# Loads of x moved among SyncE's last fetches, one more early chunk of the epilogue, and four scales on POOL, in a relational graph layer

## The chip, the cores and the metric

The kernel runs on one core of a Trainium2 chip. The time is the device time of one execution in microseconds (us), and the number that counts is the median of several runs. Engines are called TensorE (PE in the profile), VectorE (DVE), ScalarE (ACT), GpSimd (POOL) and SyncE (SP); SPq and ACTq are the DMA queues' own instructions on SyncE and ScalarE.

## The reference

```python
h = jnp.maximum(_layernorm(x, axis=-1), 0.0)        # x: 12500 nodes x 64
W = jnp.einsum('rb,bio->rio', comp, basis)          # 64 relations, 64x64 each
msg = h[src] * edge_weight                          # 200000 edges, dst sorted
s = segment_sum(msg, edge_type * N + dst).reshape(R, N, -1)
y = relu(jnp.einsum('rni,rio->no', s, W) + bias) + relu(h @ res_w.T + res_b)
y = (y - mean(y, 0)) * rsqrt(var(y, 0) + 1e-5) * gamma + beta
out = x + y
```

The statistics of the batch norm go over all 12500 nodes, so nothing of the output can be scaled before every edge has been added.

## The kernel before

**Stages.** Up to about 690 us the kernel normalises x, multiplies every node with the matrices of all 64 relations and stores the products as a table of 800,000 rows of 64 floats in DRAM (`z_table`). Then come the edges, sorted by destination, 128 to a tile. The first 512 tiles (the head, with few destination nodes) are summed by relation into the tile `zst` (in SBUF) and multiplied by the relations' matrices at the end of each of six parts: the "relations" items, line 1271. The other 1051 tiles each fetch 128 rows of the table, by row number, and are added up by a matmul with a one-hot matrix that DVE builds (line 1009, matmul line 1248). Four such tiles are a unit; DVE adds a unit's PSUM result to the accumulator `acc` two units later (line 991).

**Who fetches.** A list `sums`, made once by a formula and not by measured times, holds the order of the 1051 tiles with the head's items between them; all engines walk it. The last "relations" item of the last head part comes with tile 854. POOL fetches 1022 of the tiles, each with one indirect DMA (line 555) into a ring of NY = 36 places, each place free again when the tile 36 of its own earlier is multiplied. ScalarE fetches 9 tiles, row by row. SyncE fetches 20 tiles, row by row: tiles 63, 111, ... 831, 887, 943, 991 and 1039, one in about 50. Its row fetch is `fetch` (lines 388 to 394): for every 32 rows a load of 32 registers (line 392), then per row a register move and a DMA of 256 bytes (line 394). It has three buffers (in the tile `wp`), so for tile j it waits until its own tile j - 3 has been multiplied. DVE builds one-hots up to NOH = 20 tiles ahead.

**SyncE's order.** After the stores of the table SyncE loads the matrices and the first head rows, fetches its 20 tiles, and then:

```python
                e.wait_ge(s_rel, NHK)          # all six relation products done: zst is free
            table_landed(e)
            e.dma_start(xoflat[:, 0:whole // P * F]..., x[0:whole, :]...)   # line 490, 3 MB into zst
            e.dma_start(to, rows)                                            # line 493, 53 KB
            for n in range(NEPI):
                e.wait_ge(s_oc, n + 1)
                e.dma_start(rows, frm)                                       # line 498, out
```

The semaphore s_rel goes up by one when TensorE has done the last product of a part. DVE waits for the same semaphore before it adds that part to `acc` (line 1050). `xoflat` is the same memory as `zst`.

**The epilogue.** The nodes are cut into NEPI = 13 chunks, twelve of 1024 nodes (512 columns, two halves of the partitions) and one of 212. For a chunk TensorE adds the two halves of `acc` (`sum_halves`, line 1206), ScalarE adds the bias and applies relu (line 655), DVE adds the residual branch (line 927) and takes the statistics (line 929, `moments`). Chunks whose nodes no later edge reaches are done among the last tiles: DONE gives the groups of edges after which 9 and 11 chunks are complete, and TensorE does chunk n after tile `epi_after[n]`; DVE does its part 21 tiles later in its own order. The last two chunks, 11 and 12, come behind all tiles. Then the statistics are combined (lines 1061 to 1077), ScalarE scales the 13 chunks in place (line 728), TensorE transposes each (line 1088), DVE adds x (line 1082) and SyncE stores it (line 498).

Of the kernel before, what the change touches and what calls it, by code (L numbers as in the profile page):

```python
# [9 lines left out]
ALU = mybir.AluOpType  # L10
ACT = mybir.ActivationFunctionType
# [36 lines left out]
WIN = max(WINS)  # L48


DONE, DONE_STEP = ((176, 9), (187, 11)), 5


REGS = 32
SP_EVERY, SP_FIRST, NSP = 50, 58, 3
ACT_BATCH, ACT_REST, ACT_EPI, ACT_TILES, NACT = 14, 64, 10, 9, 3
ACT_LATE = 30


def rgcn_kernel(nc, x, src, dst, etype, weight, basis, comp, bias, res_w, res_b, gamma, beta, out):  # L60
# [31 lines left out]
    def window(u):  # L92
# [14 lines left out]
    EPI_EARLY = done_from[-1]  # L107
    epi_after = [unit_end[done_unit[k]] + (n + 1) * DONE_STEP
                 for k in range(len(DONE)) for n in range(done_from[k + 1] - done_from[k])]
    assert epi_after == sorted(epi_after) and epi_after[-1] + NOH + 1 < NZT  # L110


    epi_run = [2 * w // P for w in epi_width]
# [64 lines left out]
    with ExitStack() as ctx:  # L178
# [3 lines left out]
        def sem(name):  # L182
            return ctx.enter_context(nc.semaphore(name))
# [20 lines left out]
        def rest(size):  # L204
# [115 lines left out]
        s_g = {k: sem(f"s_g_{k}") for k in  # L320
               ("ld", "fix", "me", "zero", "clr", "bcast", "row", "idx", "y", "mul", "mm", "sum", "add", "back", "tp", "tc", "go")}

        s_e1, s_eh, s_ey, s_bst, s_st, s_sc, s_o, s_oc, s_out = (
            sem(n) for n in ("s_e1", "s_eh", "s_ey", "s_bst", "s_st", "s_sc", "s_o", "s_oc", "s_out"))
        s_cols = sem("s_cols")
        AHEAD = 2
        jobs = [("comp",), ("resw",)] + [("w", n) for n in range(F // CLS)]
# [79 lines left out]
        @block.sync  # L407
        def _(e):
            xv = x[0:(NT - 1) * P, :].rearrange("(t p) f -> p t f", p=P)
            for c in range(NLN):  # L410
                t0, t1 = c * LNT, min((c + 1) * LNT, NT - 1)
                e.dma_start(xr[:, t0:t1, :], xv[:, t0:t1, :]).then_inc(s_x[c], 16)
            e.wait_ge(s_pad, 1)
            e.dma_start(xr[0:LAST, NT - 1, :], x[(NT - 1) * P:N, :]).then_inc(s_x[NLN - 1], 16)

            e.wait_ge(s_pad, 2)
            for arr, to in ((dst, dst_i), (src, src_i), (etype, ety_i), (weight, wgt_f)):
                g1 = EH + GA * GE
                e.dma_start(to[0:GA, 0, :], arr[EH:g1].rearrange("(g n) -> g n", n=GE)).then_inc(s_zin, 16)
                e.dma_start(to[0:64, 1, :], arr[g1:g1 + 64 * GE].rearrange("(g n) -> g n", n=GE)).then_inc(s_zin, 16)  # L420
                e.dma_start(to[64:GB - 1, 1, :], arr[g1 + 64 * GE:(NG - 1) * GE].rearrange("(g n) -> g n", n=GE)).then_inc(s_zin, 16)
                e.dma_start(to[GB - 1:GB, 1, 0:LE], arr[E - LE:E].rearrange("(g n) -> g n", n=LE)).then_inc(s_zin, 16)
                if arr is not weight:
                    for a, b in ((LE, UT * P), (UT * P, GE)):
                        e.dma_start(to[GB - 1:GB, 1, a:b], arr[E - (b - a):E].rearrange("(g n) -> g n", n=b - a)).then_inc(s_zin, 16)

            def store_head(b):
                e.wait_ge(s_hg[b % NRING], 16 * HB * (b // NRING + 1))
                e.dma_start(hd[b, :, :], ring[:, b % NRING, :, :].rearrange("p i f -> p (i f)")).then_inc(s_hst[b % NRING], 16)

            stored = 0
            for n, (t, h) in enumerate(STORES):
                if n == 0:
                    e.wait_ge(s_wcopy, 2 * F // CLS)
                    e.dma_start(wd[:, :], wcopy.rearrange("p r f -> p (r f)")).then_inc(s_wd, 16)
                while stored < head_due(n):
                    store_head(stored)
                    stored += 1
                e.wait_ge(s_ez, evac_done_of_store(n))
                rows = LAST if t == NT - 1 else P  # L440
                e.dma_start(zview[t * P:t * P + rows, h * ZT * BANK:(h + 1) * ZT * BANK],
                            zst[0:rows, n % NZS, :, :].rearrange("p k n -> p (k n)")).then_inc(s_zst[n % NZS], 16)
            for b in range(stored, NHB):
                store_head(b)
            flag = fast_path_flag(e)
            with e.If(flag < 1):
                e.wait_ge(s_me, len(METAS))
                head_stored(e)
                whole = E // P
                for arr, to in ((src, idx_all), (dst, rel_all[:, :].bitcast(I32)), (etype, acc_i), (weight, wgt_all)):  # L450
                    e.dma_start(to[:, 0:whole], arr[0:whole * P].rearrange("(t p) -> p t", p=P),
                                allow_slow_non_contiguous=True).then_inc(s_g["ld"], 16)
                    e.dma_start(to[0:E - whole * P, whole:whole + 1], arr[whole * P:E].rearrange("(p t) -> p t", t=1)).then_inc(s_g["ld"], 16)
                    if arr is not weight:
                        e.dma_start(to[E - whole * P:P, whole:whole + 1],
                                    arr[whole * P:whole * P + P - (E - whole * P)].rearrange("(p t) -> p t", t=1)).then_inc(s_g["ld"], 16)
                e.wait_ge(s_g["zero"], 1)
                av = accd[:, :].rearrange("(p t) f -> p (t f)", p=P)
                width = ROWS // P * F
                cuts = list(range(0, width, 2048)) + [width]  # L460
                for a, b in zip(cuts, cuts[1:]):
                    e.dma_start(av[:, a:b], zflat[:, 0:b - a]).then_inc(s_g["clr"], 16)
                e.wait_ge(s_g["add"], 16 * NTILES)
                e.wait_ge(s_g["clr"], 16 * (len(cuts) - 1))
                e.dma_start(xo, accd[0:NT * P, :].rearrange("(t p) f -> p t f", p=P)).then_inc(s_g["back"], 16)
                e.wait_ge(s_sum, 1)
            with e.Else():
                e.wait_ge(s_ez, emptied[s_ez])
                e.wait_ge(s_wd, 16)
                e.dma_start(wf.rearrange("p r f -> p (r f)"), wd[:, :]).then_inc(s_wf, 16)  # L470
                head_stored(e)
                for b in range(2):
                    e.dma_start(hs[:, b, :, :].rearrange("p i f -> p (i f)"), hd[b, :, :]).then_inc(s_hld[b], 16)
                table_landed(e)
                e.wait_ge(s_met, 3)
                regs = [e.alloc_register(f"sp_row{k}") for k in range(REGS)]
                for j, t in enumerate(tiles_of_queue["sp"]):
                    if j >= NSP:
                        e.wait_ge(s_agg, tiles_of_queue["sp"][j - NSP] + 1)
                    for r in range(P):  # L480
                        fetch(e, regs, t, r, sp_rows[:, j % NSP, :], s_sp[j % NSP])
                e.wait_ge(s_rel, NHK)

            table_landed(e)
            def in_runs(rows, n):
                n0, n1, run = n * EPI, min((n + 1) * EPI, N), epi_run[n]
                return rows[n0:n1, :].rearrange("(i j) f -> i (j f)", j=run), xoflat[0:(n1 - n0) // run, n0 // P * F:(n0 // P + run) * F]

            whole, run = (NEPI - 1) * EPI, epi_run[0]
            e.dma_start(xoflat[:, 0:whole // P * F].rearrange("p (c r) -> p c r", c=NEPI - 1),  # L490
                        x[0:whole, :].rearrange("(c i j) f -> i c (j f)", c=NEPI - 1, j=run)).then_inc(s_xre, 16)
            rows, to = in_runs(x, NEPI - 1)
            e.dma_start(to, rows).then_inc(s_xre, 16)

            for n in range(NEPI):
                rows, frm = in_runs(out, n)
                e.wait_ge(s_oc, n + 1)
                e.dma_start(rows, frm).then_inc(s_out, 16)
            e.wait_ge(s_out, 16 * NEPI)

        @block.gpsimd
        def _(e):
# [46 lines left out]
            with e.Else():  # L549
                e.wait_ge(s_me, len(METAS))  # L550
                for q, t in enumerate(pool_tiles):
                    col = seq[t][0]
                    if q >= NY:
                        e.wait_ge(s_agg, pool_tiles[q - NY] + 1)
                    e.indirect_dma_start(out=ys[:, q % NY, :], out_offset=None, in_=table[:, :],  # L555
                                         in_offset=bass.IndirectOffsetOnAxis(ap=idx_all[:, col:col + 1], axis=0)
                                         ).then_inc(s_y[q % NY], 16)

        @block.scalar
        def _(e):  # L560
# [163 lines left out]
            e.activation(bmv[:, 4:5], bmv[:, 3:4], ACT.Sqrt).then_inc(s_st, 1)  # L724
            e.wait_ge(s_st, 9)
            for n, w in enumerate(epi_width):
                y = acc[:, n * EPI:n * EPI + w]
                e.activation(y, y, ACT.Identity, scale=bmv[:, 6:7], bias=bmv[:, 8:9]).then_inc(s_sc, 1)

        @block.vector  # L730
        def _(e):
# [245 lines left out]
            with e.Else():  # L977
# [25 lines left out]
                for kind, t, *_ in sums:  # L1003
                    if kind == "tile":
# [5 lines left out]
                                        ALU.is_equal, ALU.mult).then_inc(s_oh, 1)  # L1010
                        if k == size - 1 and u >= LAG:
                            add_up(u - LAG)
                        if t - NOH - 1 in epi_after:
                            moments(epi_after.index(t - NOH - 1))
                    elif kind == "centre":
                        b = t
                        rows = hs[:, b % 2, :, :]
# [57 lines left out]
            e.tensor_tensor(bmv[:, 7:8], bmv[:, 0:1], bmv[:, 6:7], ALU.mult).then_inc(s_st, 1)  # L1075
            e.wait_ge(s_st, 8)
            e.tensor_tensor(bmv[:, 8:9], cols[:, 3:4], bmv[:, 7:8], ALU.subtract).then_inc(s_st, 1)
            e.wait_ge(s_xre, 32)
            for n, w in enumerate(epi_width):
                t0, k = 8 * n, w // P * 2  # L1080
                e.wait_ge(s_o, n + 1)
# [4 lines left out]
        def _(e):  # L1086
# [193 lines left out]
            e.matmul(mps[:, 0, 0:2], lhsT=wmean[:, :], rhs=halves[:, :], start=True, stop=True)  # L1280
            e.matmul(mps[:, 0, 2:3], lhsT=wdiff[:, :], rhs=halves[:, 0:1], start=True, stop=True).then_inc(s_st, 1)
            for n, w in enumerate(epi_width):
                e.wait_ge(s_sc, n + 1)
                if n >= NZB:
                    e.wait_ge(s_oc, n - NZB + 1)
                for q in range(w // P):
# [27 lines left out]
```

## Time and profile before

| | us |
|---|---|
| median of 3 runs | 1996.33 (1993.78 to 1997.77) |
| profiled execution, reported time | 1995.22 |
| its span | 1993.3 |
| PE busy | 1613.3 (81%) |
| DVE busy | 921.8 (46%) |
| ACT busy | 927.5 (47%) |
| POOL busy | 1480.3 (74%) |
| mean granted TensorE clock | 0.724 |

The span is the time from the first to the last instruction on the core; the reported time holds 1.9 us more. Busy shares are means over all stages. DMA-issuing and register instructions are not counted as busy, so SyncE has no share at all and its work must be read from its own rows. The times of rows are microseconds from the span's start.

### The profile page before, as it was taken

How to read it: one execution, taken by the hardware profiler on the slowest of the kernel's cores; microseconds unless marked ns; L12 is line 12 of the kernel's file. 1: busy time of each engine (PE TensorE's matmuls, PEld its weight loads, DVE VectorE, ACT ScalarE, POOL GpSimd, SP SyncE). 2: the span in 40 equal slices, each digit the busy share in tenths (PEclk: the TensorE clock that was granted, in tenths of full speed). 3: DMA queues.
4: the chain of work that ended last, by engine and by line, in shares of the span. 5: the costliest groups of instructions: out<-in, count | busy, mean ns of one | idle time of the engine just before them, and what ended most of it. 6: DMA issues, size and time to landing. Idle time of an engine off the chain costs nothing. (4 is left out here: it accounts for less than half of the span.)

```text
span 1993.3 us, 36246 instructions
## 1 busy us (share of the span) xinstructions
PE 1613.3 (81%) x6504; PEld 822.6 (41%) x6553; DVE 921.8 (46%) x3200; ACT 927.5 (47%) x2171; POOL 1480.3 (74%) x1548
## 2 busy tenths in 40 slices
PE   4599999999999858988878798898888989845443
PEld 4243444433333335655544453453444444422222
DVE  6631111311100057888846683783856748424223
ACT  4587777777777465555524442452424424000002
POOL 6777777777777677777777777777777777777773
PEclk9999999999999655555566558558667575856556
DMA  9599999999999512222211221221221211111114
GB/s 190 203 401 404 406 405 399 406 404 404 405 398 404 185 44 49 50 54 49 55 39 38 49 49 33 44 55 33 44 44 38 49 31 41 29 27 28 28 28 140
DMA packets 121905, 308.05 MB, mean 155 GB/s; under 512 B 51100, under 2 KB 51319, under 8 KB 96358
## 3 DMA queue, kind: packets, MB, share of 16 engines
q1 hardware_dynamic: 59822, 236.64, 30.4%
q0 software_dynamic: 49088, 50.36, 11.8%
q10 hardware_dynamic: 12768, 18.71, 3.4%
q14 instruction: 169, 1.38, 0.2%
q8 instruction: 58, 0.95, 0.2%
HBM read 79.75 MB, written 225.83 MB: 153 GB/s over the span
## 5 line engine op out<-in xcount | busy, mean ns | idle before, releaser
L555 POOL DMA_INDIRECT shared<-z_table,idx_all x1022 | 982.2, 961 | 319.6 <-issue 241.0
L528 POOL DMA_INDIRECT acc<-in_x,idx_all x512 | 496.0, 969 | 162.9 <-issue 155.7
L1132 PE MATMUL zps<-wp,res 128*128 128x512 bf16 x2303 | 527.1, 383 | 39.3 <-ACT zst L578 27.9
L578 ACT ACTIVATE zst<-zps 128x512 f32<-128x512 f32 (+1 forms) x784 | 411.6, 602 | 150.6 <-DMA z_table<-zst 127.6
L1132 PEld LDWEIGHTS zps<-wp,res 128*128 128x128 bf16 x2352 | 219.5, 98 | 341.4 <-ACT zst L578 100.4
L1262 PE MATMUL mps<-res 128*128 128x160 f32 (+4 forms) x684 | 352.2, 619 | 9.1 <-issue 7.1
L700 ACT ACTIVATE res<-res,hw 128x64 f32<-128x64 f32 x512 | 176.3, 344 | 302.7 <-DVE hw L1035 128.2
L1009 DVE TENSOR_SCALAR shared<-iota,rel_all,wgt_all 128x36 f32<-128x36 f32 (+10 forms) x1051 | 314.1, 325 | 1.0 <-issue 0.7
L1248 PE MATMUL aps<-shared 128*64 128x36 f32 (+10 forms) x1030 | 191.7, 315 | 126.2 <-DVE shared L1009 54.5
L1248 PE MATMUL zps<-shared 128*64 128x36 f32 (+10 forms) x1014 | 187.8, 315 | 94.2 <-DMA shared<-z_table,idx_all 39.2
L1248 PEld LDWEIGHTS aps<-shared 128*64 128x64 f32 x1030 | 125.5, 192 | 302.2 <-issue 200.4
L1248 PEld LDWEIGHTS zps<-shared 128*64 128x64 f32 x1014 | 125.3, 193 | 265.3 <-issue 182.0
L803 DVE SCALAR_TENSOR_TENSOR shared<-zps,res 128x512 f32<-128x512 f32 (+1 forms) x25 | 17.0, 679 | 402.3 <-ACT res L607 402.3
L1262 PEld LDWEIGHTS mps<-res 128*128 128x128 f32 x684 | 170.7, 309 | 43.0 <-issue 7.9
L1271 PE MATMUL zps<-zst,res 128*64 128x256 f32 x384 | 179.5, 607 | 0.0
L1262 PE MATMUL zps<-res 128*128 128x160 f32 (+4 forms) x340 | 174.5, 615 | 0.3 <-issue 0.3
L1040 DVE TENSOR_SCALAR res<-iota,rel_all 128x160 f32<-128x160 f32 (+4 forms) x512 | 171.6, 336 | 0.2 <-issue 0.2
L701 ACT ACTIVATE res<-res,hw 128x64 f32<-128x64 f32 x512 | 170.2, 332 | 0.0
L1001 DVE TENSOR_TENSOR zst<-zst,mps 128x160 f32 (+4 forms) x342 | 124.8, 365 | 83.5 <-PE mps L1262 78.2
L661 ACT ACTIVATE zst<-ones 128x2048 f32<-128x2048 f32 x24 | 43.8, 1895 | 152.6 <-PE zps L1271 152.6
L1020 DVE TENSOR_REDUCE hm<-res 128x8 f32<-128x512 f32 x64 | 43.9, 685 | 103.4 <-DMA res<-head_rows 94.6
L1262 PEld LDWEIGHTS zps<-res 128*128 128x128 f32 x340 | 84.6, 308 | 16.7 <-issue 0.4
(152 smaller groups left out, 881.7 us busy)
## 6 DMA issues: line engine op xcount, KB each, us to landing
z_table<-zst SPq DMA_DIRECT2D x194, 1024.0 KB, 9.7
wp<-z_table SPq DMA_DIRECT2D x2560, 0.2 KB
wp<-z_table ACTq DMA_DIRECT2D x1152, 0.2 KB
head_rows<-acc SPq DMA_DIRECT2D x64, 256.0 KB, 9.9
shared<-z_table,idx_all POOLq DMA_INDIRECT x1022, 2.5
res<-head_rows ACTq DMA_DIRECT2D x62, 256.0 KB
acc<-in_x,idx_all POOLq DMA_INDIRECT x512
zst<-in_x SPq DMA_DIRECT2D x1, 3072.0 KB
```

Source lines behind the costliest of these rows:

```text
L528: e.indirect_dma_start(out=ring[:, b % NRING, i, :], out_offset=None, in_=x, in_offset=bass.IndirectOffsetOnAxis(ap=idx_all[:, t:t + 1], a ...
L555: e.indirect_dma_start(out=ys[:, q % NY, :], out_offset=None, in_=table[:, :], in_offset=bass.IndirectOffsetOnAxis(ap=idx_all[:, col:col + ...
L578: e.activation(to, frm, ACT.Copy).then_inc(s_ez, 1)
L700: e.activation(ab[:, t % NABS, 0, :], hs[:, n % 2, i, :], ACT.Identity, scale=hw[:, n % 2, i, 0:1])
L701: e.activation(ab[:, t % NABS, 1, :], hs[:, n % 2, i, :], ACT.Identity, scale=hw[:, n % 2, i, 1:2]).then_inc(s_hab, 1)
L1001: e.tensor_tensor(win, win, head_psum(t)[:, 0:w], ALU.add).then_inc(s_hadd, 1)
L1009: e.tensor_scalar(oh[:, t % NOH, 0:w], iota[:, 0:w], rel_all[:, col:col + 1], wgt_all[:, col:col + 1], ALU.is_equal, ALU.mult).then_inc(s_ ...
L1040: e.tensor_scalar(hoh[:, t % NHOH, 0:w], iota[:, 0:w], rel_all[:, t:t + 1], None, ALU.is_equal).then_inc(s_hoh, 1)
L1132: last = e.matmul(to, lhsT=stationary(px, pw), rhs=moving(px, pw), start=(a == 0), stop=(a == 2))
L1248: e.matmul(unit_psum(u)[h:h + F, 0:w], lhsT=rows, rhs=oh[:, t % NOH, 0:w], start=(k < 2), stop=(k >= size - 2)).then_inc(s_agg, 1)
L1262: e.matmul(head_psum(t)[:, 0:w], lhsT=ab[:, t % NABS, :, :].rearrange("p a f -> p (a f)"), rhs=hoh[:, t % NHOH, 0:w], start=True, stop=Tru ...
L1271: last = e.matmul(zps[0:F, NZB - 1, 0:SUM_NODES], lhsT=wf[:, q, :], rhs=by_relation[:, q, :], start=(q == 0), stop=(q == HALF - 1))
```

## The change

SyncE's wait for s_rel and the loads of x move into the loop over its 20 tiles. X_WITH = 4: the wait stands in front of the fourth tile from the end (the 17th, tile 887), and from there on one load of a chunk of x (13 in all, 12 of 256 KB and one of 53 KB) follows every 32 fetched rows. DONE gets a third entry, so chunk 11 is complete after unit 259, TensorE does its halves after tile 1044, and DVE's part of it comes at tile 1050, the last (the earlier ones stay at 21 tiles later). POOL waits, after its last gather, for the statistics and scales chunks 3, 6, 9 and 12; ScalarE scales the other nine. TensorE waits for the one or the other.

```diff
-DONE, DONE_STEP = ((176, 9), (187, 11)), 5
+DONE, DONE_STEP = ((176, 9), (187, 11), (194, 12)), 5
+POOL_SCALES = (3, 6, 9, 12)
+X_WITH = 4
...
+    moments_at = [min(t + NOH + 1, NZT - 1) for t in epi_after]
...
+            def load_x(n):
+                rows, to = in_runs(x, n)
+                e.dma_start(to, rows).then_inc(s_xre, 16)
...
+                loaded = 0
                 for j, t in enumerate(tiles_of_queue["sp"]):
                     if j >= NSP:
                         e.wait_ge(s_agg, tiles_of_queue["sp"][j - NSP] + 1)
+                    if j == len(tiles_of_queue["sp"]) - X_WITH:
+                        e.wait_ge(s_rel, NHK)
                     for r in range(P):
                         fetch(e, regs, t, r, sp_rows[:, j % NSP, :], s_sp[j % NSP])
-                e.wait_ge(s_rel, NHK)
-
-            table_landed(e)
-            whole, run = (NEPI - 1) * EPI, epi_run[0]
-            e.dma_start(xoflat[:, 0:whole // P * F].rearrange("p (c r) -> p c r", c=NEPI - 1),
-                        x[0:whole, :].rearrange("(c i j) f -> i c (j f)", c=NEPI - 1, j=run)).then_inc(s_xre, 16)
-            rows, to = in_runs(x, NEPI - 1)
-            e.dma_start(to, rows).then_inc(s_xre, 16)
+                        if j >= len(tiles_of_queue["sp"]) - X_WITH and r % REGS == REGS - 1 and loaded < NEPI:
+                            load_x(loaded)
+                            loaded += 1
...
+            e.wait_ge(s_st, 9)
+            for n in POOL_SCALES:
+                y = acc[:, n * EPI:n * EPI + epi_width[n]]
+                e.tensor_scalar(y, y, bmv[:, 6:7], bmv[:, 8:9], ALU.mult, ALU.add).then_inc(s_scp, 1)
...
             for n, w in enumerate(epi_width):
-                y = acc[:, n * EPI:n * EPI + w]
-                e.activation(y, y, ACT.Identity, scale=bmv[:, 6:7], bias=bmv[:, 8:9]).then_inc(s_sc, 1)
+                if n not in POOL_SCALES:
+                    y = acc[:, n * EPI:n * EPI + w]
+                    e.activation(y, y, ACT.Identity, scale=bmv[:, 6:7], bias=bmv[:, 8:9]).then_inc(s_sc, 1)
...
-                        if t - NOH - 1 in epi_after:
-                            moments(epi_after.index(t - NOH - 1))
+                        if t in moments_at:
+                            moments(moments_at.index(t))
...
-            e.wait_ge(s_xre, 32)
+            e.wait_ge(s_xre, 16 * NEPI)
...
-                e.wait_ge(s_sc, n + 1)
+                pools = sum(k <= n for k in POOL_SCALES)
+                if n in POOL_SCALES:
+                    e.wait_ge(s_scp, pools)
+                else:
+                    e.wait_ge(s_sc, n + 1 - pools)
```

## Rows read from the trace of the kernel before

**Rows 1.** The page, part 1: busy us, share of span, instructions.

```profile
PE 1613.3 (81%) x6504; PEld 822.6 (41%) x6553; DVE 921.8 (46%) x3200; ACT 927.5 (47%) x2171; POOL 1480.3 (74%) x1548
```

**Rows 2.** Timeline of SP: start us, us, engine, line, operation, out<-in, count.

```profile
694.92 1262.04 SPq L394 DMA_DIRECT2D wp<-z_table  x2560
1957.32 0.42 SPq L490 DMA_DIRECT2D zst<-in_x  x1
1957.79 0.80 SPq L493 DMA_DIRECT2D zst<-in_x  x1
```

**Rows 3.** Lines 394, 392 on SP: duration ns min/median/max, first and last start us.

```profile
L394 SPq DMA_DIRECT2D wp<-z_table x128: 224/225/260, 1896.1 to 1956.7; - x128
L392 SPq TENSOR_LOAD <-last_rows x80: 1902/2176/2359, 692.5 to 1941.1; - x80
```

**Rows 4.** Chain of waits from 1950 us: start us, us, what.

```profile
1962.72 6.76 DMA shared<-z_table,idx_all
```

**Rows 5.** Line 392 on SP, 1703.0 to 1703.9 us.

```profile
L392 SPq TENSOR_LOAD <-last_rows x1: 2162/2162/2162, 1703.8 to 1703.8; - x1
```

**Rows 6.** Timeline of all engines, 1732 to 1737 us.

```profile
1734.02 1.02 PE L1271 MATMUL zps<-zst,res 128*64 128x256 f32 x2
...
1735.17 0.41 DVE L1050 TENSOR_TENSOR acc<-acc,zps 64x256 f32 x1 [10.18 <-PE zps L1271]
```

**Rows 7.** Timeline of PE and POOL, short windows.

```profile
1768.24 0.39 PE L1248 MATMUL aps<-shared,wp 128*64 128x76 f32 x1 [1.90 <-DMA wp<-z_table]
...
1894.67 0.40 PE L1248 MATMUL zps<-shared,wp 128*64 128x82 f32 x1 [2.04 <-DMA wp<-z_table]
...
1948.98 0.94 POOL L555 DMA_INDIRECT shared<-z_table,idx_all  x1 [0.30 <-issue]
1951.41 0.54 PE L1248 MATMUL zps<-shared 128*64 128x82 f32 x2 [0.66 <-DMA shared<-z_table,idx_all]
```

**Rows 8.** Timeline from 1957.9 us, TensorE and DVE at tile 1039.

```profile
1957.96 0.40 PE L1248 MATMUL zps<-shared,wp 128*64 128x82 f32 x1 [6.02 <-DMA wp<-z_table]
...
1958.23 1.26 PE L1248 MATMUL aps<-shared 128*64 128x82 f32 x11
1958.63 0.24 DVE L991 TENSOR_TENSOR acc<-acc,zps 128x82 f32 x1 [8.69 <-PE aps L1248]
```

**Rows 9.** The same, 1970 to 1976 us.

```profile
1970.55 2.09 PE L1206 MATMUL mps<-acc,stack 128*64 128x512 f32 x4 [0.48 <-DVEq L1055]
...
1973.40 0.69 DVE L927 TENSOR_TENSOR acc<-acc,res 128x512 f32<-128x512 f32 x1 [2.96 <-ACT acc L655]
...
1975.35 0.51 DVE L1061 BATCH_NORM_AGGREGATE halves<-bst 128x2 f32<-128x78 f32 x1
```

**Rows 10.** Lines 473, 498, 412 on SP: duration ns min/median/max.

```profile
L473 SPq DMA_DIRECT2D res<-head_rows x2: 320/375/430, 691.5 to 691.8; - x2
...
L498 SPq DMA_DIRECT2D out_x<-zst x13: 332/332/507, 1981.5 to 1989.2; - x13
...
L412 SPq DMA_DIRECT2D res<-in_x x7: 462/2337/7235, 0.8 to 20.9; - x7
```

**Rows 11.** Timeline from 1978 us, the scale and the adds.

```profile
1978.74 8.96 ACT L728 ACTIVATE acc<-acc,bmv 128x512 f32<-128x512 f32 x13 [0.81 <-DVE bmv L1077]
1980.83 1.47 DVE L1082 TENSOR_TENSOR zst<-zst,zps 128x512 f32<-128x512 f32 x2 [2.12 <-PE zps L1088]
1982.46 6.48 DVE L1082 TENSOR_TENSOR zst<-zst,zps 128x512 f32<-128x512 f32 x11 [0.17 <-PE zps L1088]
```

**Rows 12.** Stretches: us, busy of PE PEld DVE ACT POOL, PEclk, DMA share, GB/s.

```profile
1958.00:1970.00 12.00, 3.68 (x24) 2.59 (x24) 1.33 (x6) 0.00 (x0) 4.45 (x5) 0.50 0.84 283
...
1984.00:1985.00 1.00, 0.95 (x8) 0.67 (x7) 1.00 (x3) 1.00 (x2) 0.00 (x0) 1.00 1.00 371
```

**Rows 13.** Timeline of POOL at the start.

```profile
1.12 0.20 POOL L506 MEMSET ones<- 128x128 f32 x1
1.43 0.29 POOL L508 TENSOR_SCALAR_AFFINE_SELECT ident<-ident 128x128 f32<-128x128 f32 x1
```

More of the change, by code:

```diff
@@ L109, in rgcn_kernel @@
                  for k in range(len(DONE)) for n in range(done_from[k + 1] - done_from[k])]
-    assert epi_after == sorted(epi_after) and epi_after[-1] + NOH + 1 < NZT
+    moments_at = [min(t + NOH + 1, NZT - 1) for t in epi_after]
+    assert epi_after == sorted(epi_after) and epi_after[-1] < NZT and len(set(moments_at)) == EPI_EARLY
     epi_run = [2 * w // P for w in epi_width]
@@ L321, in rgcn_kernel @@
                ("ld", "fix", "me", "zero", "clr", "bcast", "row", "idx", "y", "mul", "mm", "sum", "add", "back", "tp", "tc", "go")}
-        s_e1, s_eh, s_ey, s_bst, s_st, s_sc, s_o, s_oc, s_out = (
-            sem(n) for n in ("s_e1", "s_eh", "s_ey", "s_bst", "s_st", "s_sc", "s_o", "s_oc", "s_out"))
+        s_e1, s_eh, s_ey, s_bst, s_st, s_sc, s_scp, s_o, s_oc, s_out = (
+            sem(n) for n in ("s_e1", "s_eh", "s_ey", "s_bst", "s_st", "s_sc", "s_scp", "s_o", "s_oc", "s_out"))
         s_cols = sem("s_cols")
@@ L444, in _, with in_runs @@
                 store_head(b)
+            def in_runs(rows, n):
+                n0, n1, run = n * EPI, min((n + 1) * EPI, N), epi_run[n]
+                return rows[n0:n1, :].rearrange("(i j) f -> i (j f)", j=run), xoflat[0:(n1 - n0) // run, n0 // P * F:(n0 // P + run) * F]
+            def load_x(n):
+                rows, to = in_runs(x, n)
+                e.dma_start(to, rows).then_inc(s_xre, 16)
             flag = fast_path_flag(e)
@@ L466, in _ @@
                 e.wait_ge(s_sum, 1)
+                for n in range(NEPI):
+                    load_x(n)
             with e.Else():
@@ L479, in _ @@
                         e.wait_ge(s_agg, tiles_of_queue["sp"][j - NSP] + 1)
+                    if j == len(tiles_of_queue["sp"]) - X_WITH:
+                        e.wait_ge(s_rel, NHK)
                     for r in range(P):
                         fetch(e, regs, t, r, sp_rows[:, j % NSP, :], s_sp[j % NSP])
-                e.wait_ge(s_rel, NHK)
-            table_landed(e)
-            def in_runs(rows, n):
-                n0, n1, run = n * EPI, min((n + 1) * EPI, N), epi_run[n]
-                return rows[n0:n1, :].rearrange("(i j) f -> i (j f)", j=run), xoflat[0:(n1 - n0) // run, n0 // P * F:(n0 // P + run) * F]
-            whole, run = (NEPI - 1) * EPI, epi_run[0]
-            e.dma_start(xoflat[:, 0:whole // P * F].rearrange("p (c r) -> p c r", c=NEPI - 1),
-                        x[0:whole, :].rearrange("(c i j) f -> i c (j f)", c=NEPI - 1, j=run)).then_inc(s_xre, 16)
-            rows, to = in_runs(x, NEPI - 1)
-            e.dma_start(to, rows).then_inc(s_xre, 16)
+                        if j >= len(tiles_of_queue["sp"]) - X_WITH and r % REGS == REGS - 1 and loaded < NEPI:
+                            load_x(loaded)
+                            loaded += 1
+                assert loaded == NEPI
             for n in range(NEPI):
```

## The prediction

> **What bounds the kernel now.** I read the page first, then SyncE's own rows, then the chain of waits over the last 45 us, and last the timeline of the stretches that the change touches. The page [rows 1] shows no saturated engine over the span (PE 81%, POOL 74%), and the chain that ended last opens with SyncE's line 394, the fetch of one row of the table. SyncE's timeline [rows 2] has 2560 of these from 694.92 to 1956.96 us, in one piece. That is 63.1 us for each of 20 tiles. By kind [rows 3] a tile is 128 fetches of 225 ns and 4 register loads of 2.18 us, with register steps between them; the last tile's fetches start at 1896.1 and 1956.7, 60.6 us apart, and 60.6 plus the next tile's first register load and its steps (2.5) is the 63.1 again. So SyncE has no idle time: it is a serial queue that takes as long as it has instructions. TensorE waited for its rows [rows 7], and at the last of its tiles (tile 1039 of 1051) it stood 6.02 us [rows 8]. What ends the span [rows 4, 8, 9] is: SyncE's last fetch 1956.7, landing and tile 1039 at 1957.96, six gathered tiles at once, then the last gathers, the last one issued at 1962.72 and landed 6.76 us later, beside the 3 MB load of x that SyncE issued at 1957.32 [rows 2]; the last tile's matmul behind it, DVE's add, the two last chunks of the epilogue one after the other, statistics at 1975.35, and the scale, transpose, add and store of 13 chunks to 1993.3.
>
> **The moved wait.** SyncE's wait for s_rel (all six relation products, after which zst may be overwritten) stood behind its last fetch, where it had long been met. It now stands ahead of SyncE's 17th tile, 4 from the end, and in front of that tile's first register load. When is it met? That load started at 1703.8 [rows 5]. The last relation matmul (line 1271) is in a piece that runs from 1734.02 for 1.02 us, so it ended at 1735.04, and DVE, which waits for the same semaphore, began its add at 1735.17 [rows 6]. Nothing ahead of 1703.8 is changed, and the relation products hang on TensorE's, DVE's and ACT's order, not on the rows of SyncE's 17th tile (tile 887; the last product comes with tile 854). So SyncE stands from 1703.8 to about 1735.08: 31.25 us. Queued behind it are 512 fetches and 16 register loads, which are 253 us of serial work [rows 2, 3], and the tiles 887, 943, 991 and 1039 wait for them. Nothing takes the stall up: TensorE took tile 887 at 1768.24 after 1.90 us of waiting for these rows, tile 991 at 1894.67 after 2.04, and the last after 6.02 [rows 7, 8]. The other bound, nothing, would need the product to end 31 us sooner; I take 31.25, and 30.9 to 31.6 as its own range.
>
> **The 13 loads.** The same four tiles get 4, 4, 4 and 1 load of x, all ahead of the last tile's end. The shape (128 partitions by 2048 bytes, DRAM to SBUF) stands in line 473: 320 to 430 ns; the stores of line 498 have 332 [rows 10]. With 0.05 us to the next instruction I take 0.40 each. The 106-row piece took 798 ns at the end of SyncE's old work [rows 2]; as a store 507 [rows 10]. 12 x 0.40 + 0.85 = 5.65 us, all on the serial queue. Low end 12 x 0.37 + 0.55 = 5.0. The seven 448 KB loads of line 412 took 462 to 7235 ns, back to back [rows 10]; the new ones stand 16 us apart, so I keep the near rows, with 0.8 each (10.5) as the high end. Each moves 256 KB, 0.7 us at the 371 GB/s that the stores reach [rows 12], and delays some gathers by that, which POOL does not wait for. Removed are lines 490 and 493 behind the last fetch, on no path, and the 3 MB burst beside the last gathers; that burst costs 4.3 us now (6.76 against the 2.4 us from POOL's issue at 1948.98 to the matmul at 1951.41 [rows 4, 7]), but after the change nobody is waiting for gathers, so I credit nothing.
>
> So tile 1039 comes at 1957.96 + 31.25 + 5.65 = 1994.86. POOL is not held meanwhile: its ring has 36 places, a gather each 1.25 us (0.94 busy and 0.30 between [rows 7]), so 45 us. TensorE would stand about 35 us at tile 887 (1766.3 to 1768.24 + 31.25 + 1.7) and 38 at 991 (1892.6 to 1894.67 + 31.25 + 5.1): 31 gathers more plus the few of its usual lead. And were it held for 5 us, its last gather (1962.72) has 30 us to spare.
>
> **Chunk 11 ahead of the last tiles.** From the arrival A of tile 1039, all eleven later tiles are in the ring. Now: A = 1957.96, statistics 1975.35, A + 17.4. After: tiles 1039 to 1044 take 1.2 us (twelve matmuls of the next six tiles run to A + 1.5 [rows 8]); the wait for unit 259 is met at A + 0.9 by DVE's add at 1958.63; the halves of chunk 11 take 2.1 us (line 1206, mps), to A + 3.3; ACT 0.7; DVE 0.7 and 0.7, to A + 5.5, while TensorE does the last six tiles in 1.5. Two adds of 0.24, then chunk 12 alone, with a quarter of the columns: TensorE 0.5, a quarter of 2.09; ACT and twice DVE a quarter of 0.7 and a fixed part, 0.3 to 0.4 each; with the step of 0.1 in front of each, statistics at A + 7.6 [rows 9]. That is 9.8 us less than now: some 3.1 from chunk 11, the rest because no gather is late any more. Bounds: 8.5 to 10.5 less, as TensorE's clock stands at its lower level, 0.50 (1.2 GHz), after a wait and these rows were taken at or near it [rows 12].
>
> **POOL's four scales.** Chunks 3, 6, 9 and 12 leave ACT. ACT starts one each 0.705 us (8.96 us for 13), DVE's adds run at 0.62 once the first three are out, and the stores fill the 16 DMA engines from 1984 on (share 1.00, 371 GB/s), with the last 53 KB behind them [rows 11, 12]. The end is the stores' rate from their first byte on, and the first three chunks stay with ACT: worth 0 to 0.3 us; I take 0. That is hidden by the DMA backlog; if POOL is slow the cover is gone. No row has a scale on POOL; AFFINE_SELECT of 128 elements took 0.29 us [rows 13], so 512 are about 1.0 us, against ACT's 0.8. DVE takes chunk 3 near 1983.1 and chunk 9 near 1986.8 (0.62 each from 1982.46), TensorE 0.85 before: POOL has from 1978.74 to 1982.3 for the first and to 1985.9 for three, 2.4 us each: hidden. At 3 us each, the high end, chunk 9 is 1.9 late.
>
> On that point a page speaks against the change. POOL's first calls in this trace, a MEMSET of 0.20 us and a select of 0.29, start within 0.3 us of each other and show no load of code [rows 13]. The Trainium skill, GPSIMD Engine Reference, section 2.1 (Instruction dispatch), says that the first call of a freshly loaded kernel costs some 6 us that no instruction shows; by that rule, an estimate, chunk 3 would be some 3 us late and the total 3 us longer.
>
> **Sum**, against the profiled execution (span 1993.3, reported 1995.22, so 1.9 around it): + 31.25 + 5.65 - 9.8 = + 27.1, span 2020.4, time 2022.3. The median of the runs is 1996.33, 1.1 above the profiled one; on it 2023.4.
>
> **Rivals.** (a) The wait is met when SyncE comes to it, so the trade works as a shorter tail. For it: the tail's own sum is negative. Against: 1703.8 against 1735.04. Price: - 9.8 + 5.65 = - 4.2, with tile 1039 at 1963.6, gathers landed by 1965.2 and hidden: 1992.2. It decides if the last product ends within 4 us of the wait's start. (b) The wait holds and POOL becomes the epilogue's bound (code at first call, or 3 us a scale): + 2 to + 3.2 on top, 2026.3. For: no row of that operation; against: the selects. (c) The loads block SyncE like line 412's, with their median of 2.34 us [rows 10]: 13 x 2.34 = 30.4 in place of 5.65, + 52, 2048. Against: 3 MB in one instruction took 0.42 us on an idle queue [rows 2]. (d) TensorE's clock stays low through the last stores: chunks leave at 0.82 us, as the first three did (1980.83 to 1982.46), and not at 0.62, less what the stores' rate hides: + 1.5, 2025; inside my range.
>
> **Numbers.** Forecast, with (d) inside: 0.87; (a) 0.05; (b) 0.04; (c) 0.02; 0.02 for what I do not see. A measurement of this kernel can tell some 0.2%, 4 us. Terms at their ends: 30.9 + 5.0 - 10.5 - 0.3 = + 25 and 31.6 + 10.5 - 8.5 + 1.5 = + 35; the high end of the loads alone is unlikely, and runs of before spread by 4 us. The range is 2017 to 2031, from + 21 to + 35. Slower by over 0.2%: 0.94. Faster: (a), whose - 4.2 is at the bound, 0.03; the same 0.03.
>
> **What would show it.** In SyncE's rows: a gap of 31 us in front of a register load near 1704, ending within 0.1 us of the last line-1271 matmul; the last fetch near 1993.6; thirteen loads of 0.33 to 0.43 us. In TensorE's: waits for the rows of wp of 30 to 43 us at four tiles. POOL's last gather still near 1963. Statistics about 7.6 us after tile 1039's matmul. POOL's scales at 1.0 us, three done before DVE asks. Wrong it would be if SyncE's register load starts near 1704, or if time stands between fetches that I took as back to back.

## The result and the profile after

| | before | after |
|---|---|---|
| median, us | 1994.13 (6 runs) | 2020.08 (6 runs, 2018.48 to 2023.71) |
| profiled execution: reported, span | 1995.22, 1993.3 | 2021.45, 2019.6 |
| mean granted TensorE clock | 0.724 | 0.725 |

The ratio is 1.013, interval 1.0116 to 1.0143: 26 us slower by the medians, 26.3 by the two profiled spans. The forecast was + 27.1, at 2023.4. Of the 3.3 us between 2023.4 and 2020.08, 2.2 come from the base: the median of the kernel before was 1996.33 over three runs and is 1994.13 over six. In the text below A is the start of tile 1039's matmul, the last tile that SyncE fetches, and "statistics" is the start of DVE's BATCH_NORM_AGGREGATE.

Who waited, on SyncE's queue in the kernel after, from 1700 to 1740 us (engine and line, releaser, us in total, times, longest):

```profile
SPq L495 <- PE zps L1285: 29.6, 1, 29.6
```

Line 495 is the moved wait for s_rel, line 1285 the relation product (1271 before). The register load behind it [rows 5] and the product that releases it [rows 6] (one line's rows, then the timeline):

```profile
L395 SPq TENSOR_LOAD <-last_rows x1: 2080/2080/2080, 1734.1 to 1734.1; - x1
...
1733.04 1.02 PE L1285 MATMUL zps<-zst,res 128*64 128x256 f32 x2
...
1734.19 0.41 DVE L1064 TENSOR_TENSOR acc<-acc,zps 64x256 f32 x1 [10.18 <-PE zps L1285]
```

The product ends at 1734.06, and within 0.15 us both SyncE and DVE go on. SyncE's timeline [rows 2], a load of x in front of each next group of 32 fetches:

```profile
1700.08 49.80 SPq L397 DMA_DIRECT2D wp<-z_table  x43
1749.92 0.38 SPq L454 DMA_DIRECT2D zst<-in_x  x1
1752.62 13.62 SPq L397 DMA_DIRECT2D wp<-z_table  x32
...
1944.93 0.25 SPq L454 DMA_DIRECT2D zst<-in_x  x1
1947.63 45.23 SPq L397 DMA_DIRECT2D wp<-z_table  x96
```

The first row hides the stall: 43 fetches in 49.80 us, where 32 take 13.6. All 13 loads by line: median 370 ns, and the small one only 253.

```profile
L454 SPq DMA_DIRECT2D zst<-in_x x13: 253/370/375, 1749.9 to 1944.9; - x13
```

TensorE at SyncE's last four tiles [rows 7, 8]; the bracket is the idle time before and what ended it:

```profile
1799.57 0.39 PE L1262 MATMUL aps<-shared,wp 128*64 128x76 f32 x1 [32.44 <-DMA wp<-z_table]
...
1865.27 0.39 PE L1262 MATMUL zps<-shared,wp 128*64 128x76 f32 x1 [23.63 <-DMA wp<-z_table]
...
1929.54 0.40 PE L1262 MATMUL zps<-shared,wp 128*64 128x82 f32 x1 [27.06 <-DMA wp<-z_table]
...
1993.83 0.40 PE L1262 MATMUL zps<-shared,wp 128*64 128x82 f32 x1 [40.70 <-DMA wp<-z_table]
```

POOL's last gather starts at 1963.72 (1962.72 before), so it ran through, and 30 us ahead of A. Behind A the timeline has [rows 8, 9]:

```profile
1994.10 1.00 PE L1262 MATMUL aps<-shared 128*64 128x82 f32 x9
...
1994.80 2.11 PE L1220 MATMUL mps<-acc,stack 128*64 128x512 f32 x4
...
1996.97 0.69 ACT L668 ACTIVATE acc<-mps,cols 128x512 f32<-128x512 f32 x1 [64.08 <-PE mps L1220]
...
1997.12 0.62 PE L1262 MATMUL zps<-shared 128*64 128x82 f32 x5
1997.69 0.69 DVE L941 TENSOR_TENSOR acc<-acc,res 128x512 f32<-128x512 f32 x1 [2.10 <-ACT acc L668]
1998.41 0.69 DVE L943 BATCH_NORM_STATS2 bst<-acc 128x6 f32<-128x512 f32 x1
1999.03 0.23 DVE L1005 TENSOR_TENSOR acc<-acc,aps 128x82 f32 x1
1999.45 0.24 DVE L1005 TENSOR_TENSOR acc<-acc,zps 128x82 f32 x1 [0.20 <-DVE acc L1005]
...
1999.80 0.45 PE L1220 MATMUL zps<-acc,stack 128*64 128x128 f32 x4 [2.06 <-DVEq L1069]
...
2001.33 0.51 DVE L1075 BATCH_NORM_AGGREGATE halves<-bst 128x2 f32<-128x78 f32 x1
```

Statistics stand at A + 7.50 (A + 17.39 before). DVE takes its part of chunk 11 (lines 941 and 943) ahead of its last two adds of line 1005, whose matmuls have ended by 1997.74. The four scales and ACT's nine [rows 11]:

```profile
2004.72 6.46 ACT L742 ACTIVATE acc<-acc,bmv 128x512 f32<-128x512 f32 x9 [0.81 <-DVE bmv L1091]
2004.80 2.70 POOL L570 TENSOR_SCALAR acc<-acc,bmv 128x512 f32<-128x512 f32 x4 [40.13 <-DVE bmv L1091]
```

### The profile page after: what moved, and what is told of

It reads as the page before. It is cut to its first block and busy times, and to the rows that moved or that the text cites. A ratio compares the mean times of both kernels' runs of the same rounds, so it can differ in the third digit from the quotient of the medians.

```text
span 2019.6 us, 36258 instructions
## 1 busy us (share of the span) xinstructions
PE 1580.4 (78%) x6504; PEld 812.0 (40%) x6553; DVE 919.6 (46%) x3202; ACT 925.2 (46%) x2167; POOL 1482.1 (73%) x1552
## 5 line engine op out<-in xcount | busy, mean ns | idle before, releaser
L1262 PE MATMUL aps<-shared 128*64 128x36 f32 (+10 forms) x1030 | 178.9, 311 | 82.8 <-DVE shared L1023 58.3
L1262 PE MATMUL zps<-shared 128*64 128x36 f32 (+10 forms) x1014 | 171.1, 310 | 60.1 <-DVE shared L1023 40.8
L1262 PEld LDWEIGHTS zps<-shared 128*64 128x64 f32 x1014 | 119.9, 192 | 220.0 <-issue 187.0
L1005 DVE TENSOR_TENSOR acc<-acc,zps 128x36 f32 (+10 forms) x131 | 27.8, 213 | 149.3 <-PE aps L1262 97.9
L1262 PE MATMUL zps<-shared,wp 128*64 128x50 f32 (+9 forms) x32 | 7.4, 330 | 110.0 <-DMA wp<-z_table 110.0
```

The lines of the kernel that those rows point to most:

```text
L1262: e.matmul(unit_psum(u)[h:h + F, 0:w], lhsT=rows, rhs=oh[:, t % NOH, 0:w], start=(k < 2), stop=(k >= size - 2)).then_inc(s_agg, 1)
```

## The experiments

Medians are compared with those of the kernel before in the same set: 1994.18 for the first four, 1994.84 for the second. The ratio and its interval are estimated from the runs of a set; the ratio differs by up to 0.0009 from the quotient of the two medians. The traces need one yardstick more. Two executions differ by up to 3.8 us in when SyncE's fetches begin (692.65 to 696.46), long before the change. So SyncE's work is measured from its 16th tile's last fetch to its 20th's, which leaves that out. All columns from the fourth on are us of the profiled executions; the last tile's matmul is taken at the start of its second pass.

| kernel | median us | ratio (95%) | SyncE, 16th to 20th tile's last fetch | A | A to last tile's matmul | from there to statistics | statistics to end |
|---|---|---|---|---|---|---|---|
| before | | | 253.18 | 1957.96 | 11.76 | 5.63 | 17.97 |
| after | 2020.08 | 1.013 (1.0116 to 1.0143) | 288.41 | 1993.83 | 3.56 | 3.94 | 18.29 |
| late wait | 1988.38 | 0.9971 (0.996 to 0.9982) | 258.67 | 1960.87 | 4.37 | 3.08 | 18.65 |
| wait alone | 2014.43 | 1.0104 (1.0089 to 1.012) | 283.59 | 1985.47 | 1.91 | 5.64 | 18.10 |
| loads alone | 1990.79 | 0.9984 (0.9975 to 0.9993) | 258.44 | 1962.18 | 2.84 | 5.63 | 18.46 |
| POOL alone | 1994.84 | 0.9999 (0.999 to 1.0008) | 253.17 | 1956.15 | 11.50 | 5.63 | 17.96 |
| chunk 11 alone | 1991.24 | 0.9985 (0.9976 to 0.9994) | 253.31 | 1959.18 | 9.41 | 2.60 | 18.88 |
| loads on ScalarE | 1985.59 | 0.9963 (0.9949 to 0.9976) | 253.36 | 1955.93 | 6.22 | 2.25 | 18.82 |
| the same, no POOL | 1986.88 | 0.9965 (0.9952 to 0.9979) | 253.26 | 1956.67 | 5.05 | 2.40 | 18.80 |
| after, no POOL | 2019.44 | 1.0128 (1.0112 to 1.0143) | 288.48 | 1992.05 | 3.52 | 3.93 | 18.28 |

**Late wait.** The changed kernel with the wait and the loads three tiles from the end:

```diff
-X_WITH = 4
+X_WITH = 3
...
-                        if j >= len(tiles_of_queue["sp"]) - X_WITH and r % REGS == REGS - 1 and loaded < NEPI:
+                        if j >= len(tiles_of_queue["sp"]) - X_WITH and (r % REGS == REGS - 1 or r == 15 and not loaded):
```

> The changed kernel with the wait for s_rel and the 13 loads three tiles from SyncE's end and not four (5, 4 and 4 loads), all else kept. In the changed kernel SyncE stood 29.6 us in front of its 17th tile, and its 18th begins after the last relation product. Theory (the stall is the whole loss): SyncE runs through, tile 1039 is multiplied near 1964.2 (1993.8 - 29.6), statistics 7.5 us later near 1971.7, span near 1990, time near 1992, some 2 us under the kernel before. Rival (the loads disturb fetches and gathers, and the stall only hid that): the time stays over 2005.

Measured: 1988.38, ratio 0.9971. SyncE's queue has no wait for s_rel any more, and 26 us slower becomes 5.8 faster. The stall is the loss, and with it gone the rest of the change is a gain. The time is 3.6 us below what was expected. The span, 1987.0, is 3 us under the 1990 expected: SyncE began 3.5 us sooner in this execution than in the one from which I had taken A.

**The wait alone**, in the kernel before:

```diff
+                    if j == len(tiles_of_queue["sp"]) - 4:
+                        e.wait_ge(s_rel, NHK)
                     for r in range(P):
```

> The kernel before, with nothing but a wait for s_rel in front of SyncE's 17th tile. Theory: SyncE stands 30 to 31 us there, tile 1039 comes near 1988.5; all gathers are in by then, so the 4.3 us that the last gathers lose beside the load of x are won back, and the statistics come 8.1 us after tile 1039 (17.4 in the kernel before): plus 30.5 minus 9 is plus 21 us, time near 2016. Rival (the tail's gain comes from chunk 11 and the moved loads, not from late gathers): plus 27 us or more, 2021.

Measured: + 20.3 us (2014.43), as the theory. The queue's row:

```profile
SPq L481 <- PE zps L1273: 30.4, 1, 30.4
```

And behind A (timeline), where both chunks still come last:

```profile
1985.47 0.40 PE L1250 MATMUL zps<-shared,wp 128*64 128x82 f32 x1 [36.23 <-DMA wp<-z_table]
...
1987.87 0.24 DVE L993 TENSOR_TENSOR acc<-acc,zps 128x82 f32 x1 [0.20 <-PE zps L1250]
...
1988.21 2.09 PE L1208 MATMUL mps<-acc,stack 128*64 128x512 f32 x4 [0.49 <-DVEq L1057]
...
1993.02 0.51 DVE L1063 BATCH_NORM_AGGREGATE halves<-bst 128x2 f32<-128x78 f32 x1
```

Statistics stand at A + 7.55. With chunk 11 early, the kernel after has A + 7.50. So once tile 1039 is the last thing to arrive, putting chunk 11 ahead of the tiles behind it gives nothing: the table shows 3.56 + 3.94 in place of 1.91 + 5.64. The rows of the kernel after show why: the work of chunk 11 stands ahead of the last tiles on TensorE and ahead of the last two adds on DVE, so it is on the same path as before, in another order.

**The loads alone**, from the 18th tile, in the kernel before (the loop of the diff with the late wait's two lines; chunk 11 and the scales as before).

> The kernel before with the 13 loads among SyncE's last three tiles and the wait in front of the 18th tile; chunk 11 stays behind all tiles and ScalarE scales all chunks. Theory: SyncE's last fetch 5.6 us later (13 issues), tile 1039 near 1963.6, no gather late, statistics about 8.1 us behind it near 1971.7, 3.6 us sooner than before: time near 1991. Rival (loads are free on SyncE's queue): last fetch within 1 us of 1956.7 and a gain of 7 us. Rival (loads only cost): plus 5.6 us.

Measured: 1990.79, - 3.4. SyncE's stretch grows by 5.26 us for 13 loads, 0.40 each, so they are not free; the tail wins more, because no gather lands beside a 3 MB burst: 8.47 us from A to statistics and not 17.39. The sum of the two alone, 30.41 + 5.26 = 35.67, is the 35.23 of the kernel after within 0.5. The late wait, which adds the early chunk 11 and POOL's scales to this, has 7.45 us from A to statistics: there chunk 11 is worth some 1.0 us in the traces, while the intervals of the two ratios overlap.

**POOL alone**, the kernel before with the four scales.

> The kernel before with POOL scaling chunks 3, 6, 9 and 12, all else kept. Theory: the stores' rate on the DMA engines sets the end, so from the statistics to the end of the span it stays 18.0 us, within 0.3, and the time does not move. Rival (ACT's 0.705 us a chunk sets it): 0.5 to 1 us less. Rival (POOL's code or its port slows DVE): more than 0.5 us more, DVE's adds longer than 0.69 us.

Measured: ratio 0.9999 (0.999 to 1.0008), and 17.96 against 17.97 us from statistics to end. DVE's adds have the same 0.68 to 0.69 us.

**Chunk 11 alone**, the kernel before with the third entry in DONE and `moments_at`.

> The kernel before with chunk 11 of the epilogue ahead of the last tiles, all else kept (the 3 MB load of x behind SyncE's last fetch, ScalarE scales all). Theory: its 3.5 us of TensorE, ScalarE and DVE work fall into the time in which TensorE waits for the late gathers; the last gather still comes 6.8 us after its issue, and behind the last tile's add stands chunk 12 alone, 1.9 us to the statistics and not 5.15: minus 3.2 us, time near 1991. Rival (DVE's moments, ahead of the last two adds in its order, delay the units): 0 to minus 1 us.

Measured: 1991.24, - 3.6. From the last tile's matmul to the statistics it is 2.60 and not 5.63 us: here, with the gathers late, chunk 11 fits into a wait. Its halves run at 1960.14, and the last gathered tile is multiplied at 1968.40 (timeline):

```profile
1960.14 2.08 PE L1207 MATMUL mps<-acc,stack 128*64 128x512 f32 x4
...
1963.72 0.69 DVE L930 BATCH_NORM_STATS2 bst<-acc 128x6 f32<-128x512 f32 x1
...
1968.40 0.53 PE L1249 MATMUL zps<-shared 128*64 128x82 f32 x2 [0.28 <-DMA shared<-z_table,idx_all]
```

**The loads on ScalarE's queue**, behind its last fetched row, all else as in the kernel after:

```diff
                     if n == done_from[1]:
                         fetch_rows(ACT_TILES * P)
+                        e.wait_ge(s_rel, NHK)
+                        for k in range(NEPI):
+                            rows, to = in_runs(x, k)
+                            e.dma_start(to, rows).then_inc(s_xre, 16)
...
-                    if j == len(tiles_of_queue["sp"]) - X_WITH:
-                        e.wait_ge(s_rel, NHK)
...
-                            load_x(loaded)
```

> The changed kernel with the 13 loads of x on ScalarE's queue, behind its last fetched row (near 1887 us) and a wait for s_rel that is long met there; SyncE fetches only. Chunk 11 early, POOL scales. Theory: SyncE loses neither 29.6 us nor 5.6 us, tile 1039 comes near 1956 to 1958, and then POOL's last gather (near 1962, plus 2.5 to land) sets the tail: last matmul of a tile near 1964.8, statistics 2.4 us later, near 1967.5: 1 us less than with SyncE's late wait (1988.4), time near 1987.5. Rival (the 3 MB burst near 1890 delays gathers or SyncE's rows so far that the tail moves): 1990 or more.

Measured: 1985.59, the lowest median of all, ratio 0.9963. SyncE's stretch is back at 253.36. Against the late wait's 0.9971 the intervals overlap (0.9949 to 0.9976 and 0.996 to 0.9982), so that the 1 us expected between the two is not settled; both are faster than the kernel before and the kernel after. The burst of 3 MB near 1884 does not reach the tail. POOL's last gather lands 2.43 us after its issue (at 1959.56, and not near 1962 as expected). In the three kernels that keep the 3 MB load beside it, before, POOL alone and chunk 11 alone, it takes 6.76, 6.04 and 6.44 us.

**The same without POOL's scales**, and **the kernel after without them**.

> As the one with the loads on ScalarE's queue, but ScalarE scales all 13 chunks. Theory (stores set the end): the same within 1 us, 1987.5. Rival (ScalarE's pace sets it): up to 1 us more.

> The changed kernel with all 13 scales on ScalarE. Theory: POOL's scales are worth nothing, 2020 within 1 us. Rival: they cost 0.3 us (the changed kernel takes 18.3 us from the statistics to the end, the one before 18.0), then 2019.7; or they give up to 1 us, then 2021.

Measured: 1986.88 with 0.9965, and 2019.44 with 1.0128; neither can be told from its partner. From statistics to end: 18.80 against 18.82, 18.28 against 18.29, 17.96 against 17.97. Three pairs, 0.02 us apart at most; counted from ScalarE's first scale, whose distance from the statistics varies a little too, they are within 0.2 us. The scales on POOL are worth nothing that these runs can tell.

## Why the prediction was right or wrong, point by point

The time and the step that makes it, the moved wait, came as forecast; four things beside it did not: the range of the stall, TensorE's single waits, the reason for the tail's gain, and what sets the end behind the statistics.

- **The moved wait** (31.25): 29.64, from 1704.50 to 1734.14. The mechanism, its place and its end are as forecast. The size is 1.6 less, since in that execution SyncE reached the wait 0.7 us later and the product ended 1.0 us sooner. The range of 30.9 to 31.6 that I gave this term was too narrow: I had taken two times of one execution as fixed, and both differ between executions, here in opposite directions. The wait alone stood 30.4 us, the kernel after without POOL's scales 29.8.
- **The 13 loads** (5.65): 5.26 alone; in the kernel after 35.23 - 29.58 = 5.65, with 29.58 as the excess of the step between the 16th and 17th tile's fetches (32.19 against 2.61). The small load, which the prediction has at 0.85 with its step, had 0.25, and the twelve large ones with their step 0.42. That adds up to 5.34, so that 5.65 to the hundredth is luck.
- **Nothing takes the stall up**: right. POOL was not held. But the single waits were not the forecast ones. I had 35 and 38 us at tiles 887 and 991, and 30 to 43 at all four; they were 32.44, 23.63, 27.06 and 40.70. At tile 887 most of the difference is the shorter stall. For the two behind it, the step that failed is that TensorE would be back at POOL's pace between two of SyncE's tiles with nothing else late. ScalarE fetches its rows of tiles 935 and 983 between its own epilogue pieces, ten rows behind each, and these pieces wait for TensorE. The first of them starts at 1804.77, behind the stall at tile 887, where it was 1784.62 before; the ten rows that hold the last ones of tile 935 start at 1834.10, where they were at 1822.91. So ScalarE's tiles came late as well:

```profile
1825.62 0.34 PE L1262 MATMUL aps<-shared 128*64 128x76 f32 x2 [0.91 <-DMA shared<-z_table,idx_all]
1836.76 0.39 PE L1262 MATMUL aps<-shared,wp 128*64 128x76 f32 x1 [10.79 <-DMA wp<-z_table]
```

  That is tile 935, and tile 983 had 14.42 in the same way. These waits lie inside the time in which SyncE's next tile was missing anyway (10.79 + 23.63 = 34.4 and 14.42 + 27.06 = 41.5), so the sum did not feel them.
- **Chunk 11 and the tail** (- 9.8, statistics at A + 7.6): - 9.89 and A + 7.50. The path to A + 7.6 was right, its explanation wrong: I put 3.1 us of the gain down to chunk 11. The wait alone, without chunk 11, has A + 7.55. All of the gain comes from the gathers that were in the ring already. What I missed is the path without chunk 11: with every gather in, the last tiles take 1.9 us and both late chunks 5.6 behind them, A + 7.5 as well, and chunk 11 put ahead still holds up DVE's last adds. Chunk 11 is worth something only where TensorE waits for gathers behind tile 1044: 3.0 us behind the last tile's matmul with chunk 11 alone, some 1.0 with the late wait.
- **POOL's scales** (0, each about 1.0 us): 0, three pairs. The three of 512 columns took 0.77 us each and that of 128 took 0.45, the four together 2.70. The first began 0.08 us after ACT's, and the three of 512 columns were done at 2007.1, ahead of all need. The 6 us for a first call, the price that the prediction cites, did not show in any of the four kernels that have these scales. The reason I gave for 0, that the end is the stores' rate from their first byte on, does not hold whole: where TensorE stood longer at its lower clock the end came up to 0.9 us later (last section). What the pairs show is only that ScalarE's pace does not set it. The Trainium skill, GPSIMD Engine Reference, section 3.1 (Elementwise — side-by-side cycle accounting), has 768 to 769 ns for 512 elements at its best loop: the trace agrees, with 765 ns as the median of this line.
- **The sum**: start of the wait 0.66 later, SyncE's stretch + 35.23, landing - 0.03, tail - 9.89, epilogue + 0.32: 26.3, the difference of the spans. Forecast 27.1.
- **The rivals**: (a), the wait met on arrival, needed the product within 4 us; it came 29.6 later. (b), (c): 0.77 and 0.37 us. (d), the clock, was seen in part, next section.

## What to carry to other kernels

A queue that runs without a gap has no cheap place for a wait that is not yet met. Before a wait is moved ahead on it, read the time at which it will be met and the time at which the queue comes to the new place; here one tile later (63 us) made a loss of 26 us into a gain of 6. And a gain in the tail belongs to whatever comes last there: chunk 11 gave 3 us, 1 us or nothing, by what the engine was waiting for.

## What the runs showed beside that

From statistics to end the spans differ by 0.9 us, 17.96 to 18.88, though the work in them is the same but for where four scales run. What differs most is when TensorE's granted clock goes from the lower level (0.50, 1.2 GHz) to the upper (1.00, 2.4 GHz) behind the transposes' start: 7.4 us after the statistics in the kernel before and after, up to 10.2 with chunk 11 alone. The stretches from 7.4 to 10.2 us behind the statistics, before and then chunk 11 alone (columns as in [rows 12]):

```profile
1982.75:1985.55 2.80, 2.70 (x22) 2.13 (x21) 2.80 (x6) 2.80 (x5) 0.00 (x0) 0.99 0.94 342
```

```profile
1978.59:1981.39 2.80, 2.80 (x15) 2.80 (x14) 2.30 (x4) 2.80 (x5) 0.00 (x0) 0.50 0.89 324
```

In the same 2.8 us TensorE starts 22 matmuls against 15, DVE 6 of its adds against 4, and the stores move 342 against 324 GB/s. At the lower level DVE's adds follow each other in 0.85 us, at the upper in 0.60. That is rival (d), at most 0.9 us of its 1.5.

The rise does not account for all of it. With the wait alone it comes 9.4 us after the statistics, and yet the end stands at 18.10. There ScalarE's first scale starts 2.99 us after the statistics and not 3.39 (before), as the four small matmuls of the statistics took some 0.25 us each, with the clock at 1.00, and not 0.35 at 0.50. And the kernel after has the rise where the kernel before has it and starts its last store 13.72 us behind the statistics (before 13.80), but ends 0.3 us later, with POOL's scales and without. The cause of that is open.

In both kernels of the two stretches TensorE had been at 0.50 up to that rise while it transposed without a gap; the kernel before had also had 3.4 us at 1.00 around its two late chunks, just ahead of the statistics, and chunk 11 alone had none. That does not explain it either: the late wait had 3.4 us at 1.00, ending 1.0 us ahead of its statistics, and rose only 9.3 us after them. What decides when the rise comes was not tested.
